# Decoder block: the output matrix's tiles over six steps, two context buffers and a last store in parts

## The edit

The output matrix's tiles are made two to a step in steps 6 and 7 and one to a step in steps 8 to 11. Their staging buffers are laid out anew: `yT` now overlaps only the second staging slot, which the last two tiles leave unused (both go to the first), so the first transposes of the attention's result wait for the signs of the first 30 tiles instead of the last tile's transposes. In the second half there is a second context buffer `kv1` for sequences 3, 5, 7 and so on; the context of a sequence from 4 on is loaded a whole sequence earlier than before, that of sequence 3 at the end of sequence 1. TensorE no longer waits for GpSimd's constants, and VectorE only ahead of its first use of `rank_of`. The last sequence's result is stored in four parts, each after its own addition.

```diff
-    for g in range(4):
-        made[NPAIR - 2 + g] = [(3, 2 * g), (3, 2 * g + 1)]
+    made.update({6: [(3, 0), (3, 1)], 7: [(3, 2), (3, 3)], 8: [(3, 4)], 9: [(3, 5)],
+                 10: [(3, 6)], 11: [(3, 7)]})
...
+    def slot(n):
+        return 0 if n >= 4 * DT - 2 else (n - NQKV) % 2
+
+    def slot_before(n):
+        return n - 1 if n == 4 * DT - 1 else n - 2
...
             def load_sum(m):
+                if m == 0:
+                    sp.wait_ge(halved, 2 * 4 * DT)
...
             def transpose_y(b):
                 sp.wait_ge(y_lo, NPAIR * b + NPAIR)
                 if b > 0:
                     sp.wait_ge(j_ready, ready(("o", b - 1, 3)))
                 else:
-                    for i in range(2):
-                        sp.wait_ge(*half_transposed(4 * DT - 1, i))
+                    sp.wait_ge(signs, 4 * DT - 2)
...
+        kv1 = sb("kv1", [P, NT, D])
+
+        def kv(b):
+            return kv1 if b > 2 and b % 2 else kv0
...
             def store(f):
-                for j in range(4):
-                    sp.wait_ge(*freed(("e", f, j)))
-                sp.dma_start(out_t[f], x2[f % 3][:]).then_inc(out_done[f % 3], 16)
+                if f < NB - 1:
+                    for j in range(4):
+                        sp.wait_ge(*freed(("e", f, j)))
+                    sp.dma_start(out_t[f], x2[f % 3][:]).then_inc(out_done[f % 3], 16)
+                else:
+                    for j in range(4):
+                        cols = bass.ts(j % 2, BANK)
+                        sp.wait_ge(*freed(("e", f, j)))
+                        sp.dma_start(out_t[f][:, j // 2, cols], x2[f % 3][:, j // 2, cols]) \
+                            .then_inc(out_done[f % 3], 16)
...
-                if s == 1 and 0 < b < NB - 1:
+                if s == 1 and 0 < b < NB - 2:
                     sp.wait_ge(j_ready, ready(("k", b, 3)))
                     sp.wait_ge(v_done, 2 * b)
-                    sp.dma_start(kv[:], ctx_t[b + 1]).then_inc(ctx_in, 16)
+                    load_context(b + 1 if b == 1 else b + 2)
...
                 transpose_probabilities(g)
+                if b == 1 and s == NPAIR - 1:
+                    sp.wait_ge(sums_out, 16 * NT)
+                    load_context(3)
...
-            pe.wait_ge(zeroed, 3 + E)
             for g in range(GEND):
...
                     if kind == "k":
-                        pe.wait_ge(ctx_in, 16 * b)
-                        transposes(kv, ("k", b, k))
+                        pe.wait_ge(*context_in(b))
+                        transposes(kv(b), ("k", b, k))
...
                 dve.wait_ge(gating, 7 * f + 2)
+                if f == 0:
+                    dve.wait_ge(zeroed, 3 + E)
...
-            dve.wait_ge(zeroed, 3 + E)
             for g in range(GEND):
```

## The program it belongs to

```python
# x, ctx: (16, 256, 1024) f32; 16 heads of 64; weights 1024 x 1024
def reference(x, ctx, w_q, w_k, w_v, w_o, A, B, Wr, br):
    w = [ternary(m) for m in (w_q, w_k, w_v, w_o)]   # per row and group of 128 columns: sign * scale
    n = layernorm(x)
    q, k, v = rope(heads(n @ w[0].T)), rope(heads(n @ w[1].T)), heads(n @ w[2].T)
    x = x + merge(causal_softmax(q @ k.T / 8) @ v) @ w[3].T
    q = heads(layernorm(x))                          # second half: the context is both keys and values
    x = x + merge(causal_softmax(q @ heads(ctx).T / 8) @ heads(ctx))
    z = layernorm(x)                                 # one of 8 experts of rank 64 for each token
    logits = z @ Wr.T + br
    e, weight = argmax(logits), max(softmax(logits))
    return x + weight * ((z @ A[e].T) @ B[e].T) / 64
```

## Baseline

| | |
|---|---|
| time, median of 3 runs | 2311.79 us (2311.33 to 2315.63) |
| profiled execution: its time, and its span | 2309.48 us, 2307.4 us |
| TensorE (PE) busy | 2084.3 us, 90% |
| VectorE (DVE) busy | 1721.9 us, 75% |
| ScalarE (ACT), GpSimd (POOL) busy | 50%, 43% |
| mean granted TensorE clock | 0.968 |
| median from issue to landing, 64 KB swap | 2.0 us |
| the same, 512 KB store of the sums | 3.3 us |
| the same, 1 MB load of a context | 5.6 us |
| the same, 1 MB store of the result | 4.5 us |
| first memset of GpSimd in the second half starts at | 1616.33 us |

### One profiled run, no edit

One profiled execution on the slowest core, in us unless ns is written; L12 is line 12 of the kernel. 1 busy time (PEld: TensorE's weight loads), 2 busy tenths in 40 slices (PEclk: granted clock), 3 DMA queues, 4 the chain that ended last, 5 costly groups with the idle time before them and its releaser, 6 DMA issues. The chain is left out here.

```text
span 2307.4 us, 51844 instructions
## 1 busy us (share of the span) xinstructions
PE 2084.3 (90%) x19560; PEld 1356.4 (59%) x19560; DVE 1721.9 (75%) x4655; ACT 1160.7 (50%) x2662; POOL 992.9 (43%) x924
## 2 busy tenths in 40 slices
PE   1555799999999999999999999997789999999988
PEld 1343566666666666666666666665455555555544
DVE  8998677777777787777777777766577777777764
ACT  6776433443433343343333334434667766676661
POOL 4333334333333343344333333433556565655650
PEclk9787899999999999999999999997899999999999
DMA  8866556656556656656566566568868778787852
GB/s 237 179 148 145 131 124 147 149 124 159 134 136 143 144 133 151 142 133 149 130 157 140 132 151 141 124 158 211 219 144 214 168 201 178 183 196 165 194 108 69
DMA packets 737865, 357.08 MB, mean 155 GB/s; under 512 B 684104, under 2 KB 684360, under 8 KB 737616
## 3 DMA queue, kind: packets, MB, share of 16 engines
q1 hardware_dynamic: 737616, 353.77, 65.6%
HBM read 104.11 MB, written 49.28 MB: 66 GB/s over the span
## 5 line engine op out<-in xcount | busy, mean ns | idle before, releaser
L893 POOL TENSOR_TENSOR halves<-prob,halves 128x384 f16<-128x384 f32 x256 | 237.4, 928 | 561.3 <-ACT halves L812 561.3
L68 PE MATMUL ps_j<-xT,wT 128*128 128x256 f16 x3588 | 410.1, 275 | 21.9 <-DMA wT<-rows_qkv 21.9
L98 DVE CUSTOM_DVE_ANT_0 prob<-ps_s,mask 128x128 f32<-128x128 f32 (+1 forms) x1024 | 304.8, 354 | 136.9 <-PE ps_s L88 131.9
L68 PEld LDWEIGHTS ps_j<-xT,wT 128*128 128x128 f16 x3588 | 353.8, 99 | 81.3 <-issue 22.2
L104 ACT ACTIVATE prob<-prob,negmax 128x128 f32<-128x128 f32 x512 | 202.0, 394 | 270.0 <-DVE negmax L98 269.6
L1052 DVE TENSOR_TENSOR raw<-raw,cos 128x512 f32<-128x512 f32 x128 | 135.5, 1059 | 256.4 <-DMA swp<-raw 256.4
L801 ACT ACTIVATE raw<-ps_j,factor_qk 128x256 f32<-128x256 f32 x156 | 65.4, 470 | 430.6 <-PE ps_j L68 430.6
L68 PE MATMUL ps_t<-xT,wT 128*128 128x256 f16 x2300 | 260.9, 274 | 0.0
L105 ACT ACTIVATE prob<-prob,negmax 128x256 f32<-128x256 f32 x512 | 252.9, 494 | 0.0
L1558 POOL TENSOR_TENSOR halves<-prob,halves 128x768 f16<-128x768 f32 x128 | 210.6, 1645 | 90.2 <-ACT halves L1502 90.0
L68 PEld LDWEIGHTS ps_t<-xT,wT 128*128 128x128 f16 x2300 | 225.8, 98 | 37.3
(11 more groups left out here) (206 smaller groups left out, 3813.6 us busy)
## 6 DMA issues: line engine op xcount, KB each, us to landing
swp<-raw SPq DMA_DIRECT2D x512, 64.0 KB, 2.0
xin<-in_x SPq DMA_DIRECT2D x33, 512.0 KB, 4.4
kv_ahead<-in_ctx SPq DMA_DIRECT2D x16, 1024.0 KB, 5.6
x_kept<-after_self_attention SPq DMA_DIRECT2D x16, 1024.0 KB, 5.6
xres<-in_x SPq DMA_DIRECT2D x31, 512.0 KB, 4.3
after_self_attention<-xres SPq DMA_DIRECT2D x30, 512.0 KB, 3.3
queries<-q2T SPq DMA_DIRECT2D x30, 512.0 KB, 3.1
out<-x SPq DMA_DIRECT2D x10, 1024.0 KB, 4.5
```

The source lines that it names most:

```text
L68: last = pe.matmul(out, lhs(t[0], a), rhs(t[1], a), start=a == 0 and t is terms[0], stop=a == n_tiles - 1 and t == (0, 0))
L98: dve.tensor_tensor_reduce(scores[:, cols], bank[:, cols], hidden, scale, NO_SCORE, ALU.add, ALU.min, least[:, n:n + 1]).then_inc(done, 1)
L893: pool.tensor_tensor(halves[:, e, 1, :], prob[:, e], halves[:, e, 0, :], ALU.subtract).then_inc(prob_lo, 1)
```

## Forecast, written ahead of the run

The prediction took TensorE, busy 90% of the span, to bound most of the kernel. Its terms, 6 + 10 + 0.5 + 2 = 18.5 us off 2311.79, gave 2293 us, expected within 2284 to 2304 us.

## Measured

The kernel needs nearly the same time, 0.33% less.

The changed kernel takes 2305.53 us (median of 7 runs, 2300.23 to 2308.59) against 2314.42 us of the kernel before in the same runs (2311.33 to 2316.82): a ratio of 0.9967, 95% interval 0.9956 to 0.9979. The medians lie 8.9 us apart; by the ratio the gain is 7.6 us, 4.9 to 10.2 by its interval. The forecast was 2293 us in 2284 to 2304; the time lies 1.5 us above that range, and more than half of the forecast gain of 18.5 us is missing.

The account below looks back on a forecast made before the run.

Parts of the forecast that it names:

- the wait for the context: Second half: TensorE waits 15.6 us in 12 pieces for the context buffer; about 14 us goes, 10 us kept as gain.
- other outcome: Whole kernel: tiles delay qk in the first half and VectorE takes over context waits; about 2317 us, slower given 0.04.
- the other half: First half: tiles in steps 10 and 11 delay qk where values and first output projection wait; 7 us lost.
- The first half: Steps 8 to 11 of the first half: moving a weight tile and ending SyncE's wait gains 6 us.
- second term: First half, later wait of 4.38 us: SyncE's wait goes, the moved tile eats most of it; 1 us gained.
- the weight tile taken out: First half, between the scores at 218.53 and 237.85: one of two weight tiles leaves; 5 us gained.
- The begin and the end: Second half's begin: TensorE starts sooner after GpSimd's first memset, 0.5 us; kernel's end: smaller last store, 2 us.

## Review

### Why the prediction missed

**Main cause: the wait for the context was not on the path, so its end was worth 1.4 us and not 10.** The prediction read 15.6 us of TensorE's waits for the one context buffer, saw that "VectorE and the transposes of probabilities are close behind", and kept 10 us. This is the step that failed. They were not behind it: they set the time whether the context came early or late. With the second buffer put into the old kernel alone the time was 2309.95 us against 2311.67, ratio 0.9994 (0.9984 to 1.0004), so that even the 1.4 us are not clear of nothing. In the changed kernel step 3 of a sequence, in which TensorE transposes the next context's keys, is 1.52 us shorter and step 4 is 1.80 us longer. In the sequence that was followed, ScalarE's copy of the probabilities, which waits for earlier transposes to have read its buffer, starts 4.08 us after step 3's scores, 4.13 before; the keys' copies, VectorE's statistics and the maxima follow it, and the scores of step 5 come 10.02 us after those of step 3, 10.06 before. In the second half TensorE's waits for keys and probabilities grew by 15.6 us while those for the context fell by 15.3. The prediction had this as one half of its other outcome ("VectorE takes over the context waits whole") at about 2317 us, where its terms add up to 2316.3; the other half, 7 us lost in the first half, did not come.

**What sets that chain is the load itself.** A transpose of probabilities that left 2.2 us behind the 1 MB context load took 4.84 us to land. With nothing changed but the step in which the contexts are loaded, 6 instead of 1, it took 3.7 us, ScalarE's wait ended, and the kernel took 2290.83 us, ratio to before 0.9911 (0.9897 to 0.9926) against 0.9967 of the change as it stands. The second buffer made the load early enough to be moved to step 6, and the change left it where it does harm. The Trainium skill, page "DMA: Bandwidth & Descriptors", section "Queues, rings and completion order", says that what SyncE issues goes into one ring on each of the same 16 DMA engines, and that each engine takes its descriptors in ring order. The runs are in line with it: a transpose that left just as early in its step landed 1.1 us sooner once the load ahead of it in SyncE's order was gone. Whether it waited in the ring or shared the bandwidth, they don't tell.

**The first half won 3.9 us and not 6: its second term failed.** The prediction counted 5 us for the weight tile taken out from between the scores of steps 8 and 9, and 1 us more in step 11, where it took SyncE's wait for the last weight transposes to be what made `qk` (the rotated queries and keys) late. The first was sized right: that interval fell by 5.67 us (19.32 to 13.65). The wait of SyncE did go: the transposes of the attention's result into `yT` leave at 241.05 instead of 255.09, and the swap behind them, the transfer that reorders the data for the rotation, at 245.03 instead of 258.75. But nothing was won there: TensorE waited 4.90 us for `qk`, 4.38 before, and in the traces the three intervals behind step 9 took back 1.00, 0.85 and 0.91 us. The tile moved into step 11 stands ahead of the rotation on VectorE, and VectorE waited 6.2 us for its load, since the last two tiles share one slot and SyncE came to the load behind the transposes into `yT` and the swap. With that one load issued first, TensorE's wait was 0.66 us and the scores of step 12 started 4.7 us sooner, at 272.20 us. With the tiles' new plan alone in the old kernel the time was 2307.05 us against 2311.67, ratio 0.9983 (0.9972 to 0.9995), 1.2 to 6.5 us; the 6 us lie within that interval, so that the shortfall in the total is not shown, and its cause in that stretch is, by the trace.

**The begin and the end were sized right.** In the second half TensorE starts 0.04 us after GpSimd's first memset instead of 0.64: 0.6 us, 0.5 forecast. From the end of the last addition to the end of the span it is 2.5 us instead of 4.6: 2.1 us, 2 forecast. Both are read from the two traces; no run has either change alone. The Trainium skill, page "Perfetto Trace Analysis", section "DMA Optimizations", says that a DMA split into smaller ones may let some of them start sooner; here three of the four parts left while TensorE was still at work.

The sum with the measured terms is 1.4 + 3.9 + 0.6 + 2.1 = 8.0 us, and 7.6 us were measured by the ratio (4.9 to 10.2). The first two terms are uncertain by 2 to 3 us each, so that the sum comes this close is luck.

### What to carry to other kernels

A wait of the busiest engine is worth its length only if the work it then does was what the next wait hung on: follow the next stage's start back through the other engines, and see whether the awaited thing is in that chain at all. If the interval from this stage to the next but one is set elsewhere, the wait only moves. When a new buffer lets a transfer leave earlier, ask where it collides with the small transfers on the path, and put it where the DMA engines have little else to do. And when work is moved to a later step, move its load in the issuing order too.

### What the runs showed that was not expected

The place of one 1 MB load in each sequence among otherwise equal instructions, step 6 of 8 instead of step 1, was worth 13 us here (0.9967 - 0.9911 of 2311.67 us), about 1.2 us in each sequence. It is more than the whole change brought, 7.6 us by the same ratio. The unchanged steps 9 to 12 of the first half of the old kernel ended 2.0 us apart in two profiled executions (279.38 and 277.39), so a step of a trace is to be compared in several executions before a microsecond of it is believed.
